# First attention of a fused four-layer kernel: biases placed elsewhere, a matrix product split, squarings one expert later

**Profile.** One profiled execution on the slowest core, in us unless ns is written; L12 is line 12 of the kernel. 1 busy time (PEld: TensorE's weight loads), 2 busy tenths in 40 slices (PEclk: granted clock), 3 DMA queues, 4 the chain that ended last, 5 costly groups with the idle time before them and its releaser, 6 DMA issues.

```text
span 119.8 us, 2795 instructions; the slowest of 8 cores (118.6 to 119.8 us)
## 1 busy us (share of the span) xinstructions
PE 109.4 (91%) x1049; PEld 96.2 (80%) x1049; DVE 71.2 (59%) x254; ACT 62.9 (53%) x184; POOL 27.1 (23%) x54
## 2 busy tenths in 40 slices
PE   6979997999999999996999989979889898999992
PEld 6958885999987799784799957667879686999991
DVE  1358377534658788565389984977763865322151
ACT  4024813575438899892177276742800652575640
POOL 5139926283003000200860006201001012000000
PEclk9999999999999999999999999999999999999999
DMA  1789999999999999820000000000000000000000
GB/s 41 122 225 190 257 247 306 323 369 314 257 335 327 319 316 327 354 96 0 0 0 5 3 0 3 5 0 0 0 0 5 0 0 0 0 5 3 0 0 25
DMA packets 4048, 14.31 MB, mean 119 GB/s; under 512 B 577, under 2 KB 1730, under 8 KB 3394
## 3 DMA queue, kind: packets, MB, share of 16 engines
q1 hardware_dynamic: 4034, 14.13, 38.5%
HBM read 14.06 MB, written 0.07 MB: 118 GB/s over the span
## 4 chain that ended last, share of the span: by engine, by line
PE 63%; DVE 17%; ACT 7%; issue 4%; DMA 4%; POOL 1%; SPq 1%; POOLq 0%; DVEq 0%
PE bank L1545 16%; PE bank L1564 12%; PE bank L1332 5%; ACT hs L558 5%; PE bank L1457 5%; PE bank L1471 4%; DMA params<-params_in 4%; PE bank L1295 2%; DVE rinv L876 2%; DVE negmb L867 2%; PE bank L1319 1%; ACT early L624 1%; PE bank L1439 1%; PE bank L1250 1%; POOL rs L401 1%
## 5 line engine op out<-in xcount | busy, mean ns | idle before, releaser
L1545 PE MATMUL bank<-xnT,moe 128*128 128x128 f32 x160 | 21.8, 278 | 0.3 <-DVE xnT L786 0.3
L1457 PE MATMUL bank<-ones 128*128 128x128 f32 x132 | 19.8, 296 | 1.1 <-POOL ones L403 1.1
L1545 PEld LDWEIGHTS bank<-xnT,moe 128*128 128x128 f32 x160 | 19.5, 192 | 0.7 <-DVE xnT L786 0.7
L1457 PEld LDWEIGHTS bank<-ones 128*128 128x128 f32 x132 | 18.4, 213 | 1.1 <-POOL ones L403 1.1
L659 ACT ACTIVATE hs<-bank,moe 128x128 f32<-128x128 f32 x48 | 13.9, 368 | 8.3 <-PE bank L1545 8.3
L1564 PE MATMUL bank<-moe,hs 128*128 128x128 f32 x120 | 16.6, 278 | 0.0
L1564 PEld LDWEIGHTS bank<-moe,hs 128*128 128x128 f32 x120 | 14.8, 192 | 0.4
L397 POOL TENSOR_TENSOR rstd<-veps,neghalf 128x1 f32<-128x1 f32 x7 | 3.9, 557 | 38.4 <-DVE veps L772 32.6
L1019 DVE SCALAR_TENSOR_TENSOR acc<-bank,wgt,acc 128x128 f32<-128x128 f32 x16 | 5.6, 349 | 10.2 <-PE bank L1564 10.1
L512 ACT ACTIVATE early<-bank 128x384 f32<-128x384 f32 (+2 forms) x10 | 4.8, 480 | 5.2 <-PE bank L1713 1.7
L1471 PE MATMUL bank<-early 128*128 128x128 f32 x48 | 6.6, 281 | 0.0
(11 more groups left out here) (328 smaller groups left out, 217.9 us busy)
## 6 DMA issues: line engine op xcount, KB each, us to landing
moe<-moe_in SPq DMA_DIRECT2D x4, 1028.0 KB, 16.6
moe<-moe_in SPq DMA_DIRECT2D x4, 768.0 KB, 18.4
moe<-moe_in SPq DMA_DIRECT2D x4, 514.0 KB, 12.4
params<-params_in SPq DMA_DIRECT2D x1, 1100.0 KB, 11.6
params<-params_in SPq DMA_DIRECT2D x1, 802.0 KB, 8.4
params<-params_in SPq DMA_DIRECT2D x1, 768.0 KB, 10.4
params<-params_in SPq DMA_DIRECT2D x1, 455.0 KB, 5.5
early<-gens_in SPq DMA_DIRECT2D x1, 384.0 KB, 5.1
```

The source lines that it names most:

```text
L1457: mm(bank[ps][:, 0:128], ones[:], ones[:], start=True, stop=True)
L1545: last = mm(dst, expert(m, e)[:, cols], xnT[:, n], start=True, stop=True)
```

**Old kernel.**

- time, median of three runs: 121.45 us
- span of the profiled execution, slowest of 8 cores: 119.8 us (118.6 to 119.8)
- TensorE busy: 109.4 us, 91%
- VectorE busy: 71.2 us, 59%
- ScalarE busy: 62.9 us, 53%
- GpSimd busy: 27.1 us, 23%
- mean granted TensorE clock, by core: 0.998 to 1.000
- one 384-column copy group on ScalarE (L512), mean: 480 ns
- chain that ended last: PE 63%, DVE 17%, ACT 7%, issue 4%, DMA 4%

**Task.**

```python
def _L0_xattn_ref(q, k, v, in_proj_w, in_proj_b, out_w, out_b):
    ...
    vp = (v @ Wv.T + bv).reshape(B, nW, W, H, hd)
    scores = jnp.einsum('bnqhd,bnkhd->bnhqk', qp, kp) * scale
    attn = jax.nn.softmax(scores, axis=-1)
    out = jnp.einsum('bnhqk,bnkhd->bnqhd', attn, vp).reshape(B, L, D)
    return out @ out_w.T + out_b
...
def _forward(x, ...):          # experts of layer 0
    ...
    xn = (x - mu) * jax.lax.rsqrt(var + EPS) * ln_gamma + ln_beta
    abel_out = _gelu(xn @ abel_w + abel_b)
    logits = xn @ moe_gate_w + moe_gate_b
    ...
    moe_out = jnp.einsum('ebsd,bse->bsd', eo, w_dense)
    for i in range(NROT):
        moe_out = moe_out @ expm(gens[i])
    ...
    mixed = abel_out * (1.0 - gate) + moe_out * gate
    return residual + mixed
```

**Modification.** In the first attention the bias of the values is added where the values are formed, as a second product into the same bank, in place of one of the two filler products there. GpSimd adds the output's bias, which a new load broadcasts to 128 rows, to x in SBUF (`base`), and the product with the identity takes `base` in place of x. Both bias products thereby leave the end of the attention. The sums of the softmax now all precede the products with the values. The fourth-order product is split: its first half stands between the sums of the second and third group, its second half behind the output projection. The last product of the polynomial (`mid` times `high`) moves behind the transposition of the norm; its sum on VectorE stands between the transposed norm and the router's scores. The transposition of the power matrix moves behind the first expert's up product and the abelian product; its copy on ScalarE moves from before the experts to behind the first expert's GELU and the abelian GELU. Every squaring step comes one expert later, and so do the two rotation steps.

```diff
@@ -38,8 +38,8 @@
-LOADS = [("l0_wq", "l0_bk"), ("l0_bv", "gc_b"), ("l1_wq", "l1_gate"), ("l2_wq", "null_v"), ("l2_wg", "l2_wd"),
-         ("l3_wq", "l3_b2"), ("l0_wv", "l0_wv")]
+LOADS = [("l0_wq", "l0_bk"), ("ln_gamma", "gc_b"), ("l1_wq", "l1_gate"), ("l2_wq", "null_v"), ("l2_wg", "l2_wd"),
+         ("l3_wq", "l3_b2"), ("l0_wv", "l0_bv")]
 FIRST_VALUES = 6
@@ -328,7 +331,7 @@
-        WARM, EARLY_FILL, LATER_FILL = 9, 3, 2
+        WARM, EARLY_FILL, LATER_FILL = 9, 3, 1
@@ -363,6 +366,8 @@
             load_params(1)
+            lo, width = ROW_AT["l0_bo"]
+            sp.dma_start(bo_wide[:], rows_in[:, lo:lo + width].broadcast_to([T, D])).then_inc(bo_loaded, 16)
             sp.dma_start(consts[:, 0:masks], consts_in[:, 0:masks]).then_inc(consts_loaded, 16)
@@ -458,6 +463,9 @@
             pool.wait_ge(high_summed, 1)
+            pool.wait_ge(x_moved, 16)
+            pool.wait_ge(bo_loaded, 16)
+            nc.gpsimd.tensor_tensor(base[:], x[:], bo_wide[:], ALU.add).then_inc(base_ready, 1)
             link(nc.gpsimd.tensor_tensor(pw[:, 0], scaled[:, 1], idt3, ALU.add))
@@ -642,6 +650,11 @@
                 for e in range(E):
+                    if m == 0 and e == 1:
+                        act.wait_ge(abel_ps, 1)
+                        nc.scalar.activation(abel[:, 0], bank[5][:, 0:128], ACT.Gelu).then_inc(abel_ready, 1)
+                        act.wait_ge(pw_turned, 1)
+                        copy(pw[:, 1], bank[7][:, 0:384].rearrange("p (g n) -> p g n", g=3)).then_inc(pw_ready, 1)
                     if m != 1 and e == 3:
@@ -659,14 +672,12 @@
                         last.then_inc(h_ready, 1)
-                    if m == 0 and e == 0:
+                    if m == 0 and e == 1:
                         squared_half(0, 0)
                         squared_half(0, 1).then_inc(sq_ready, 1)
-                        act.wait_ge(abel_ps, 1)
-                        nc.scalar.activation(abel[:, 0], bank[5][:, 0:128], ACT.Gelu).then_inc(abel_ready, 1)
-                    if m == 0 and e == 1:
+                    if m == 0 and e == 2:
                         squared_half(1, 0).then_inc(turn_ready, 1)
-                    if m == 0 and e == 2:
+                    if m == 0 and e == 3:
                         squared_half(1, 1).then_inc(sq_ready, 1)
@@ -722,8 +733,6 @@
             keys_values(1, 2)
-            act.wait_ge(pw_turned, 1)
-            copy(pw[:, 1], bank[7][:, 0:384].rearrange("p (g n) -> p g n", g=3)).then_inc(pw_ready, 1)
             experts(0)
@@ -773,8 +782,7 @@
                     nc.vector.tensor_scalar(veps[:, 8:9], mv[:, 1, 1:2], EPS, None, ALU.add).then_inc(mv_ready, 1)
-                    residual(0)
-                    series_sum()
+                    series_middle()
                 if n in (2, 3, 4, 7):
@@ -789,6 +797,8 @@
                                         ALU.mult).then_inc(xn_ready, 1)
+                if n == 1:
+                    residual(0)
@@ -796,17 +806,22 @@
-            def series_eighth():
+            def series_high():
...
                 dve.wait_ge(high_summed, 1)
+                nc.vector.scalar_tensor_tensor(high[:, 0], bank[6][:, 0:384].rearrange("p (g n) -> p g n", g=3), X7 / X4 * FOURTH,
+                                               high[:, 0], ALU.mult, ALU.add).then_inc(high_ready, 1)
+
+            def series_middle():
+
+                dve.wait_ge(gen_ps, 4)
                 nc.vector.scalar_tensor_tensor(mid[:, 1], gen2[:, 1], X3 * SCALED ** 2 / FOURTH,
-                                               bank[7][:, 0:384].rearrange("p (g n) -> p g n", g=3), ALU.mult, ALU.add)
-                nc.vector.scalar_tensor_tensor(high[:, 0], bank[6][:, 0:384].rearrange("p (g n) -> p g n", g=3), X7 / X4 * FOURTH,
-                                               high[:, 0], ALU.mult, ALU.add).then_inc(mid_ready, 1)
+                                               bank[7][:, 0:384].rearrange("p (g n) -> p g n", g=3), ALU.mult,
+                                               ALU.add).then_inc(mid_ready, 1)
             def series_sum():
-                dve.wait_ge(gen_ps, 4)
+                dve.wait_ge(gen_ps, 5)
                 dve.wait_ge(low_summed, 1)
@@ -869,6 +884,7 @@
                     series_fourth()
+                    series_high()
@@ -876,8 +892,6 @@
                 nc.vector.tensor_tensor(oT[:, K], values_at(K), rinv[:], ALU.mult).then_inc(oT_ready, 1)
-                if K == 0:
-                    series_eighth()
                 dve.wait_ge(out_ps, K + 1)
@@ -977,6 +991,7 @@
                                             ALU.add).then_inc(xnT_ready, 1)
+                    series_sum()
                 gate_scores(m)
@@ -1027,10 +1042,10 @@
-                    if m == 0 and 0 < e < 2 * SQUARINGS - 4:
-                        squared((e + 3) // 2, (e - 1) % 2)
-                    elif m == 0 and 0 < e < 2 * SQUARINGS - 2:
-                        rotation_step(e - (2 * SQUARINGS - 4))
+                    if m == 0 and 1 < e < 2 * SQUARINGS - 3:
+                        squared((e + 2) // 2, e % 2)
+                    elif m == 0 and 1 < e < 2 * SQUARINGS - 1:
+                        rotation_step(e - (2 * SQUARINGS - 3))
                     if e == 4 and m != 1:
@@ -1271,7 +1286,8 @@
                     pe.wait_ge(params_loaded[FIRST_VALUES], 16)
-                    mm(bank[6][:, 0:128], ctxT[:], par("l0_wv"), start=True, stop=True).then_inc(kv_ps, 1)
+                    mm(bank[6][:, 0:128], ctxT[:], par("l0_wv"), start=True, stop=False)
+                    mm(bank[6][:, 0:128], par("l0_bv").broadcast_to([D, T]), ident, start=False, stop=True).then_inc(kv_ps, 1)
                     keep_clock(LATER_FILL)
@@ -1304,8 +1320,8 @@
                 def old_rows():
-                    pe.wait_ge(x_moved, 16) if K == 0 else pe.wait_ge(x_ready, 2 * K)
-                    mm(out_of(K), ident, x[:], start=K == 2, stop=False)
+                    pe.wait_ge(base_ready, 1) if K == 0 else pe.wait_ge(x_ready, 2 * K)
+                    mm(out_of(K), ident, x[:] if K else base[:], start=K != 1, stop=False)
@@ -1320,27 +1336,33 @@
-                def values(r):
+                def onto(dst, r, s, left):
+                    tile, h = slice(TILE * s, TILE * (s + 1)), HG * r + s
+                    return mm(dst[tile], left, Ex[:, T * h:T * (h + 1)], start=r == 0, stop=True, skip_group_check=True)
+
+                def sums(r):
...
                         pe.wait_ge(exp_ready, g + r + 1)
-
-                    def onto(dst, s, left, first):
-                        tile, h = slice(TILE * s, TILE * (s + 1)), HG * r + s
-                        return mm(dst[tile], left, Ex[:, T * h:T * (h + 1)], start=first, stop=True, skip_group_check=True)
-
                     for s in range(HG):
...
                             pe.wait_ge(head_exp_ready, s + 1)
-                        last = onto(sums_at(K), s, Oz[:, TILE * r:TILE * (r + 1)], r == 0)
+                        last = onto(sums_at(K), r, s, Oz[:, TILE * r:TILE * (r + 1)])
                     if r == GR - 1:
                         last.then_inc(sums_done, 1)
+
+                def products(r):
+
                     for s in range(HG):
-                        last = onto(values_at(K), s, Vz[:, TILE * (HG * r + s):TILE * (HG * r + s + 1)], r == 0)
+                        last = onto(values_at(K), r, s, Vz[:, TILE * (HG * r + s):TILE * (HG * r + s + 1)])
                     if r == GR - 1:
                         last.then_inc(av_done, 1)
+
+                def values(r):
+                    sums(r)
+                    products(r)
@@ -1409,10 +1431,14 @@
                     less_maxima(3)
+                    sums(0)
+                    sums(1)
+                    pe.wait_ge(lift_ready, 1)
+                    product_half(gen2, lift, 6, 0).then_inc(gen_ps, 1)
+                    sums(2)
+                    sums(3)
                     for r in range(GR):
-                        values(r)
-                    pe.wait_ge(lift_ready, 1)
-                    product(gen2, lift, 6).then_inc(gen_ps, 1)
+                        products(r)
                 else:
@@ -1429,18 +1455,13 @@
                     values(3)
-                if K == 0:
-                    values_bias()
-                    row_bias()
                 if K != 1:
...
                 if K == 0:
-
-                    pe.wait_ge(mid_ready, 1)
-                    product_half(mid, high, 6, 0).then_inc(gen_ps, 1)
+                    product_half(gen2, lift, 6, 1).then_inc(gen_ps, 1)
@@ -1471,11 +1492,6 @@
                 return last
-
-            def product(left, right, ps):
-
-                product_half(left, right, ps, 0)
-                return product_half(left, right, ps, 1)
@@ -1508,13 +1524,12 @@
                 n = [1, 3, 7][m]
+                turn_norm(n)
                 if m == 0:
-                    pe.wait_ge(pw_summed, 1)
-                    for i in range(3):
```

(27 more changed lines are left out.)

**Forecast.** TensorE was taken to set the time where the change acts. The 1.0 us lead was to be spent to about zero before the third expert, then 0.3 to 0.4 us added at the experts' end: 121.75 us, range 120.9 to 122.3.

**After the run.** About level: a run takes 0.39% more time than it did.

The changed kernel takes 121.90 us against 121.39 us before (medians of four runs each). The ratio is 1.0039, with a 95% interval of 1.0026 to 1.0052: slower by 0.3 to 0.6 us. All cores of the profiled run show a granted TensorE clock of 1.000.

What follows compares the result with a forecast made beforehand.

Steps and rivals of the forecast that it cites:

- The biases are real work: Ahead of the output projection: two bias products leave TensorE's queue, some 0.84 us; projection at 16.4 us, 1.0 us earlier.
- the end of the softmax sums: Ahead of the output projection: the sums end hardly earlier, since half a fourth-order product now stands among them.
- the added VectorE sum: First attention, VectorE: it may hold the reciprocal behind the softmax sums up by 0.1 us.
- The lead is spent before the third expert: First experts: the powers' copy queues on ScalarE behind tanh and GELUs, ends about 22.5 us; lead about zero.
- The idle time of TensorE: Before the first squaring: TensorE runs out of work near 21.7 us and idles about 0.8 us.
- The final sum of the polynomial: Ahead of the router, on VectorE: the final series sum delays the router by about 0.35 us.
- The later rotation steps: End of the experts: last rotation copy and its VectorE reduction come later against TensorE's work, adding 0.3 to 0.4 us.
- The sum: Whole kernel: +0.3 to +0.4 us, 121.75 us, with a chance of 0.45 for slower by over 0.2%.
- The way to the other side: First squaring: the powers' copy is in time, no wait, 0.8 us of lead survives; time 121.0 us.

**Why the direction was right, and which steps missed.**

The kernel became slower, 121.39 to 121.90 us, because the 0.79 us that the change wins ahead of the first expert is spent again on TensorE's own path, with more on top. The main cause is one matrix, the powers, which is now formed behind the norm: TensorE waits 0.56 us for ScalarE's copy of it ahead of the first squaring, and its transposition costs 0.33 us where it had cost nothing. Four terms, counted on TensorE's weight loads, give the 0.39 us by which the stretch from the first attention's scores to the next layer grew (27.30 to 27.69 us):

- won at the first up product: -0.79 us;
- transposition of the powers, which before filled a wait for the norm, now between the first two up products: +0.33 us (21.30 to 21.63). That it cost nothing before is read from the transposition of the norm, which starts 0.06 us behind the end of the norm on VectorE in both kernels (19.76 and 19.82 us before, 18.91 and 18.97 us now);
- wait for ScalarE's copy of the powers ahead of the first squaring: +0.56 us. The second up product starts at 21.63 us and takes 0.45 us, and the squaring starts at 22.64 us;
- two waits at the end of the experts, since the rotation steps come one expert later and fewer products stand between them: +0.22 us and +0.09 us.

The sum is 0.41 us, 0.02 us above the stretch. The wait for the copy is shown by removing it: with the copy put ahead of the router's tanh and the first GELU the kernel took 121.45 us, against 121.51 us for the kernel before on that chip, and the stretch shrank by 0.46 us. The loss at the end is shown by adding it alone: with only the squarings and rotation steps one expert later, the stretch of the kernel before grew by 0.30 us on the cores at full clock. The transposition's 0.33 us is read from the rows alone; no run moved it by itself.

What the prediction said, point by point.

**The biases are real work, and the projection moves 1.0 us forward.** The direction was right and the size was off. It moved 0.78 us. The term that missed is the end of the softmax sums, which I expected hardly earlier than before, with 0.1 us on top for the added VectorE sum. Counted from the scores, the last sums' weights are loaded by 6.81 us (14.53 + 0.38 - 8.10) and before by 6.46 us (14.38 + 0.24 - 8.16). The reciprocal starts 0.34 us behind that in both kernels, at 7.15 us (15.25 - 8.10) against 6.80 us (14.96 - 8.16). So the whole delay of 0.35 us comes from TensorE: from the first load of the sums to the end of the last it takes 1.82 us (13.09 to 14.91), with half of the fourth-order product among them, where it took 1.47 us (13.15 to 14.62) with three groups of value products among them. The added VectorE sum ends at 15.20 us, with the sums, and adds nothing that can be seen. With the biases moved and nothing else the kernel took 121.35 us against 121.51 us, because the norm waited behind the polynomial's sums; only together with the rearranged polynomial does the lead reach the first expert (0.79 us against 0.16 us there). What the rearranged polynomial does without the bias edits was not run.

**The lead is spent before the third expert, by the copy of the powers on ScalarE.** The mechanism held; of its sizes, the sum came out better than the terms. Forecast was the end of the copy near 22.5 us (22.59 measured) and no lead left. The two kernels have done the same work when the third up product starts after the squaring (23.98 us) and when, before, the second squaring starts after the second up product (23.94 us); counted from the scores the changed kernel is then 0.10 us behind. The idle time of TensorE was put at 0.8 us and is 0.56 us, since TensorE ran out of work at 22.08 us and not near 21.7 us. The transposition of the powers, 0.33 us on TensorE there, stood in none of my terms. The lead had been put 0.2 us too high and the idle time 0.24 us too high, and with the missing 0.33 us these nearly cancel. That the forecast of no lead came out within 0.1 us was in part luck.

**The final sum of the polynomial, on VectorE, delays the router by 0.35 us.** The delay at the router's sum is 0.26 us: from the scores, 12.39 us against 12.92, where the lead had been 0.79. A second delay was not foreseen: the difference of the two largest scores on VectorE took 0.41 us instead of 0.18 us (more on it in the last section), which took the lead at tanh down to 0.32 us. It lies on the chain to the copy.

**The later rotation steps add 0.3 to 0.4 us at the end of the experts.** They add 0.30 us, by the mechanism that was given (a later VectorE reduction, a wait of 0.40 us in place of 0.31 us) and one more wait, 0.22 us, of the same kind ahead of the second rotation step.

**The sum.** I had +0.3 to +0.4 us and 121.75 us, with a chance of 0.45 for slower. The measured time is 121.90 us. The stretch gives +0.39 us; the timed difference is 0.3 to 0.6 us. The remaining 0.1 us between trace and medians is inside that interval, and nothing shows where it would lie.

**The way to the other side, 121.0 us if the copy were in time.** This did not hold. With the copy put ahead of tanh and GELU, and so in time, the kernel was even with the kernel before (121.45 us against 121.51), not 0.4 us ahead: the transposition had moved out of a wait into work (0.48 us there, from its start to that of the next product) and the 0.30 us at the end remained. Putting squarings and rotation back as well brought no more, 121.57 us against 121.51: the second squaring then waited 0.32 us for the copies of the first. How much of the loss at the end can be had back by another order was not tried.

**What to carry to other kernels.**

Taking work off the busiest engine pays only up to the next wait; follow the value that everything behind the stretch needs (here the power matrix) through every in-order queue that it crosses, and not only the engine that was relieved. A short product that fills a wait is free, and the same product moved behind the wait costs its length (0.33 us here). If a chain of small steps is laid between large ones, moving it one place later hides the latency at its start and exposes it at its end: price both ends, and test each alone.

**What the runs showed of the hardware beyond the expectation.**

**VectorE beside GpSimd.** In the changed kernel the difference of the two largest router scores (128 x 1, both operands in SBUF) took 0.40 to 0.41 us on each of the eight cores; in the three kernels without the rearranged polynomial it took 0.16 to 0.19 us. The timeline of the changed kernel, core 2, shows what ran beside it:

```profile
20.82 0.45 POOL L481 TENSOR_TENSOR xres<-xres,x 128x128 f32<-128x128 f32 x1
20.88 0.41 DVE L1096 TENSOR_TENSOR sm<-mx 128x1 f32<-128x1 f32 x1
```

It starts inside GpSimd's addition and ends 0.02 us after it. The Trainium skill, "SBUF — State Buffer", section "Who interferes with whom", says that a VectorE instruction with two SBUF inputs contends with a GpSimd instruction that reads SBUF, through a port pair that only one of them can hold. This row agrees; the sum of the router's weights, 0.17 us at 22.46 us inside a GpSimd instruction of 0.54 us that starts at 22.30, shows no such stretch, so the overlap alone is not enough to tell, and the ends of GpSimd's rows are rough. No run here moved the addition away by itself.

**The clock.** With only the squarings one expert later, two cores of the profiled run fell to half clock (0.50 in 21.40 to 24.40 us on core 2), for a loss of 1.62 us on those cores, and eight of the nine runs have a core with a mean clock of 0.984 to 0.986. TensorE had waited 0.49 us and 0.69 us between 17.7 and 19.5 us on that core, as it does in the kernel before, whose cores show 0.998 or more; what differs behind the waits is that the one-row and the abelian product and an up product follow the first up product, and not the twelve loads of the squaring. The Trainium skill, "TensorE: Matmul & The Clock Gate", section "What's actually happening", has the array at 1.2 GHz or 2.4 GHz according to how busy it has recently been, which agrees with the level of 0.50. Why these two cores and not the other six was not settled, nor was the cause of the fall. The changed kernel, with the same late squarings and longer waits, showed 0.999 or more on every core of its four runs.
